# Another order of work in attention, mamba and the result scatters, and the second expert network's inputs loaded during the last mamba batch

## The diff under test

In attention VectorE takes the statistics of a later sequence ahead of the copies of the transposes, and ScalarE makes the rounded copy of the cosines one step later, between the first and the last two angles. In mamba the turns of TensorE are placed anew, two of them (X and O) split in halves; the second dt of a batch is made at the batch's own start and not at the end of the one before; one diagonal goes from ScalarE to GpSimd; the first network's results are added on GpSimd with four operations a token tile, not on VectorE with two. In the second expert network scatters and fetches alternate one by one. Buffers that both stages share hold the second network's weights, lists, identity and first four tiles of tokens; mamba's own buffers lie in the same places, and each part is loaded in the last batch once mamba is done with it.

```diff
@@ attention, VectorE
+                if st.has(3):
+                    h, n, b = st.half(3), st.turn(3), st.item(3)
+                    dve.wait_ge(xin_loaded[h], 16 * (n + 1))
+                    for t in range(TT):
+                        nc.vector.bn_stats(stats[:, t, :], xin[h][:, t, :])
...
                 if st.has(2):
                     h, n = st.half(2), st.turn(2)
...
-                if st.has(3):
-                    h, n, b = st.half(3), st.turn(3), st.item(3)
-                    dve.wait_ge(xin_loaded[h], 16 * (n + 1))
...
@@ attention, ScalarE
+                if st.has(1):
+                    angles(st, (0, 1))
+                if st.has(0):
+                    h, b = st.half(0), st.item(0)
+                    act.wait_ge(trig_in_used, 3 * b + 3)
+                    nc.scalar.activation(trig_hi[h][:, NF:2 * NF, :], trig[:, NF:2 * NF, :], ACT.Copy)\
+                        .then_inc(trig_high, 1)
+                if st.has(1):
+                    angles(st, (2, 3))
...
@@ expert network, buffers
+        else:
+            kept = ROUTE["kept"]
+            id_sb, slots, pair_row, owner = kept["ident"], kept["slots"], kept["rows"], kept["owner"]
+            w_1a = kept["w_1a"][:, :].rearrange("p (k e a r) -> p k e a r", k=KT, e=E, a=2)
...
+            xg = [kept["x"][:, HS * D * r:HS * D * (r + 1)].rearrange("p (h d) -> p h d", h=HS) for r in range(XR)]
...
-            if not first:
-                load_weights(sp)
...
@@ expert network, GpSimd
             for j in range(MT):
                 if j + 2 < MT:
                     power(j + 2)
-                if j >= 2 and not first:
-                    scatter(j - 2, 0)
-                if j + XR < MT:
-                    for h in range(HS):
+                for h in range(HS):
+                    if j >= 2 and not first:
+                        scatter(j - 2, h)
+                    if j + XR < MT:
                         fetch(j + XR, h)
-                if j >= 2 and not first:
-                    scatter(j - 2, 1)
@@ mamba, TensorE's table
     TURNS = {
         0: [("T", 0, 1), ("T", 1, 1)],
-        2: [("DU", 1, 0), ("U", 0, 1)],
+        1: [("DT", 1, 0)],
+        2: [("U", 0, 1)],
         3: [("Y", 3, -1), ("U", 1, 1)],
-        5: [("V", 0, 1)],
+        5: [("DU", 1, 0), ("V", 0, 1)],
...
-        15: [("DT", 3, 0)],
+        16: [("DT", 3, 0)],
         17: [("O", 0, -1)],
+        18: [("O", 0, -1)],
         19: [("X", 0, 1)],
-        20: [("Y", 1, 0), ("DU", 3, 0)],
+        20: [("X", 0, 1), ("Y", 1, 0), ("DU", 3, 0)],
...
-        24: [("Z", 0, 1)],
-        25: [("Z", 1, 1)],
-        26: [("DU", 0, 1)],
+        25: [("Z", 0, 1)],
+        26: [("Z", 1, 1), ("DU", 0, 1)],
         27: [("Y", 2, 0)],
-        28: [("DT", 1, 1)],
...
@@ mamba, buffers
-        win = sb("win", [P, KT, 2 * DI])
+        win = kept["w_1b"][:, 0:2 * KT * DI].rearrange("p (k e) -> p k e", k=KT)
...
@@ mamba, the DMA queue
+                if st.has(0) and st.item(0) == NB - 1:
+                    for name, part in (("slots", P), ("rows", P), ("owner", 1)):
+                        sp.dma_start(kept[name][0:part, :], ROUTE[name][0:part, :]).then_inc(listed, 16)
+                    sp.wait_ge(ex_stored, 16 * NTK)
...
+                    sp.wait_ge(z_full, CT * NB)
+                    sp.wait_ge(v_full, CT * NB)
...
             for n in range(-2, NB + 1):
                 emit(Step(n // 2, n % 2, NB))
+            sp.wait_ge(kept_loaded, 16 * (2 * KT + 7))
             sp.wait_ge(stored, 16 * NB)
@@ mamba, GpSimd
+            def add_experts(t):
...
+                for k in range(TOPK):
+                    y = ex_y[t % XC][k]
+                    nc.gpsimd.tensor_scalar(y[:, :], y[:, :], tok_w[:, t, k:k + 1], None,
+                                            ALU.mult).then_inc(ex_weighed, 1)
+                pool.wait_ge(ex_weighed, 3 * t + 2)
+                nc.gpsimd.tensor_tensor(ex_x[:, r, :], ex_y[t % XC][0][:, :], ex_x[:, r, :],
+                                        ALU.add).then_inc(ex_weighed, 1)
+                pool.wait_ge(ex_weighed, 3 * t + 3)
+                nc.gpsimd.tensor_tensor(ex_x[:, r, :], ex_y[t % XC][1][:, :], ex_x[:, r, :],
+                                        ALU.add).then_inc(ex_added, 1)
...
+                    if i == 0 and st.has(0):
+                        diagonal(st, 0, 5)
-                    if i in (10, 17) and st.has(0):
+                    if i in (3, 10, 18) and st.has(0):
                         finish_dt(st, 0, i // 8 + 1)
...
+            pool.wait_ge(stored, 16 * (NB - 1))
+            for n in range(2 * XT):
+                nc.gpsimd.indirect_dma_start(kept["x"][:, D * n:D * (n + 1)], None, out.rearrange("b s d -> (b s) d"),
+                                             bass.IndirectOffsetOnAxis(kept["slots"][:, n:n + 1], 0)).then_inc(x_kept, 16)
+            pool.wait_ge(x_kept, 16 * 2 * XT)
...
```

More of the change, by code:

```diff
@@ L311, in emit, with angles @@
             def emit(st):
-                if st.has(1):
+                def angles(st, fs):
                     b = st.item(1)
                     act.wait_ge(reduced, 5 * b)
-                    for f in range(NF):
+                    for f in fs:
                         r = f % 2
@@ L500, in expert_ffn @@
         ps_y = psum("ps_y", [P, HS, D])
[L502 to L505, removed]
+        if first:
+            r_loaded = sem("r_loaded")
+            w_loaded = sem("w_loaded")
+            up_loaded = sem("up_loaded")
+            down_loaded = sem("down_loaded")
         s_ranked, s_high, s_split, s_downed = sem("s_ranked"), sem("s_high"), sem("s_split"), sem("s_downed")
-        x_loaded = sem("x_loaded")
         consts_set = sem("consts_set")
@@ L516, in expert_ffn @@
         y_full, y_ready = sem("y_full"), sem("y_ready")
[L517 to L521, removed]
+        if first:
+            y_stored = [sem(f"y_stored{r}") for r in range(2)]
+        else:
+            y_spread = sem("y_spread")
+            x_loaded = sem("x_loaded")
+            y_got = [sem(f"y_got{g}") for g in range(NT // YG)]
+            weighed, added = sem("weighed"), sem("added")
+            stored = sem("stored")
         def load_weights(sp):
@@ L716, in expert_ffn @@
         s_2a = [sb(f"s_2a{r}", [P, FT, R]) for r in range(2)]
-        xg = [sb(f"xg{r}", [P, HS, D]) for r in range(XR)]
+        if first:
+            xg = [sb(f"xg{r}", [P, HS, D]) for r in range(XR)]
+        else:
+            xg = [kept["x"][:, HS * D * r:HS * D * (r + 1)].rearrange("p (h d) -> p h d", h=HS) for r in range(XR)]
         xn = [sb(f"xn{r}", [P, HS, D]) for r in range(2)]
@@ L788, in _ @@
             pool.wait_ge(consts_set, 1)
-            if not first:
-                pool.wait_ge(r_loaded, 64)
-            for h in range(HS):
-                fetch(0, h)
-            for h in range(HS):
-                fetch(1, h)
+            if first:
+                for j in range(2):
+                    for h in range(HS):
+                        fetch(j, h)
             power(0)
             power(1)
-            for j in range(2, XR):
-                for h in range(HS):
-                    fetch(j, h)
+            if first:
+                for j in range(2, XR):
+                    for h in range(HS):
+                        fetch(j, h)
             for j in range(MT):
@@ L822, in measure @@
                 r = j % 2
-                dve.wait_ge(x_got[j % XR], 16 * HS * (j // XR + 1))
+                if first:
+                    dve.wait_ge(x_got[j % XR], 16 * HS * (j // XR + 1))
+                elif j >= XR:
+                    dve.wait_ge(x_got[j % XR], 16 * HS * (j // XR))
                 if j >= 2:
@@ L932, in ranks_in @@
             def ranks_in(j, e):
-                if j == 0:
+                if j == 0 and first:
                     act.wait_ge(w_loaded, 16 * 2 * KT)
@@ L955, in _ @@
             ranks_in(0, e)
-            act.wait_ge(up_loaded, 64)
+            if first:
+                act.wait_ge(up_loaded, 64)
             split(0, e)
@@ L1058, in _ @@
                     down(j, 0)
+    if not first:
+        ROUTE["hold"].close()
+        held.extend(ROUTE["held"])
     nc.clear_and_free_semaphores(held)
@@ L1125, in mamba @@
     }
-    order = [turn for i in sorted(TURNS) for turn in TURNS[i]]
+    order = list(dict.fromkeys(turn for i in sorted(TURNS) for turn in TURNS[i]))
+    HALVES = {turn: [i for i in sorted(TURNS) if turn in TURNS[i]] for turn in order}
     BANK = {(kind, k): n % 2 for n, (kind, k, _) in enumerate(order)}
@@ L1131, in mamba, with keep @@
     assert len(order) % 2 == 0
+    FF = ROUTE["w1b"].shape[1]
+    ER = ROUTE["w1b"].shape[0]
+    NH = ROUTE["slots"].shape[1]
+    XT = 4
+    hold = ROUTE["hold"] = ExitStack()
+    def keep(name, shape, dt=F32):
+        return hold.enter_context(nc.sbuf_tensor("k_" + name, shape, dt))
```

(66 more changed lines are left out.)

148 lines of the change are left out of this document (78 added, 70 removed).

## The computation

```python
x = x + attention(layernorm(x))      # cos and sin of scaled Q and K, softmax, values
x = x + experts(layernorm(x))        # 2048 tokens, 2 of 8 experts each, low-rank weights
x = x + mamba(layernorm(x))          # which itself adds its own input
x = x + experts(layernorm(x))        # the same weights and routes again
...
# attention
sim = cos(theta_q) @ cos(theta_k).T + sin(theta_q) @ sin(theta_k).T
out = softmax(sim / sqrt(d)) @ V
# an expert, for the tokens routed to it
h = gelu(xr @ w1A[e].T @ w1B[e]); ye = h @ w2A[e].T @ w2B[e]
# mamba, for each time step
h = exp(dt * A) * h + dt * B * u
y = sum_over_n(h * C) + u * D
out = (y * silu(z)) @ out_proj
```

## Where the time went without the edit

| | |
|---|---|
| median of 3 runs | 2896.8 us (2893.92 to 2900.17) |
| the profiled execution | 2905.51 us, its span 2903.7 us |
| granted TensorE clock, mean | 0.949 |
| PE busy | 2515.0 us (87%) |
| VectorE (DVE) busy | 2285.2 us (79%) |
| ScalarE (ACT) busy | 1994.6 us (69%) |
| GpSimd (POOL) busy | 1852.0 us (64%) |

### Profiler output for the unedited kernel

One profiled execution on the slowest core, in us unless ns is written; L12 is line 12 of the kernel. 1 busy time (PEld: TensorE's weight loads), 2 busy tenths in 40 slices (PEclk: granted clock), 3 DMA queues, 4 the chain that ended last, 5 costly groups with the idle time before them and its releaser, 6 DMA issues. The chain is left out here.

```text
span 2903.7 us, 42331 instructions
## 1 busy us (share of the span) xinstructions
PE 2515.0 (87%) x15334; PEld 1944.6 (67%) x15334; DVE 2285.2 (79%) x2356; ACT 1994.6 (69%) x2937; POOL 1852.0 (64%) x1165
## 2 busy tenths in 40 slices
PE   5999998498788999989999989999999999974883
PEld 4878786365366767767777677777776777763552
DVE  6888884454189999999999999988888888894453
ACT  3656554165588788787887887877878879760552
POOL 1212121232279888888888898887888888884552
PEclk9999999699799999999999999999999999997897
DMA  1212110522313033032140240330302303304233
GB/s 50 66 44 65 43 58 29 124 79 72 100 51 125 28 105 128 9 127 99 34 132 26 106 125 2 117 105 14 117 25 93 118 3 108 102 2 111 67 96 121
DMA packets 143523, 219.77 MB, mean 76 GB/s; under 512 B 27108, under 2 KB 110180, under 8 KB 143332
## 3 DMA queue, kind: packets, MB, share of 16 engines
q1 hardware_dynamic: 135172, 194.97, 21.1%
q0 software_dynamic: 8160, 22.29, 2.8%
HBM read 174.69 MB, written 42.53 MB: 75 GB/s over the span
## 5 line engine op out<-in xcount | busy, mean ns | idle before, releaser
L1426 POOL TENSOR_TENSOR m_state<-m_state,m_c_all 128x1024 f32<-128x1024 f32 x512 | 1201.5, 2367 | 213.0 <-DVE m_state L1533 211.4
L1533 DVE TENSOR_TENSOR_SCAN m_state<-m_decay,m_ps_d 128x1024 f32<-128x1024 f32 x512 | 1150.7, 2272 | 78.2 <-PE m_ps_d L1853 58.2
L1594 ACT ACTIVATE m_decay<-m_dt,m_aneg 128x511 f32<-128x511 f32 x1024 | 659.2, 709 | 35.1 <-DVE m_state L1533 33.7
L1853 PEld LDWEIGHTS m_ps_d<-m_bdiag,m_duT 128*128 128x128 f32 x4096 | 508.7, 198 | 161.8 <-issue 95.4
L1853 PE MATMUL m_ps_d<-m_bdiag,m_duT 128*128 128x128 f32 x4096 | 526.9, 284 | 75.3 <-DVE m_state L1533 73.3
L1866 PE MATMUL m_ps_y<-m_ident,m_state 128*128 128x128 f32 x4096 | 526.0, 275 | 9.4 <-POOL m_state L1426 9.4
L1866 PEld LDWEIGHTS m_ps_y<-m_ident,m_state 128*128 128x128 f32 x4096 | 471.6, 143 | 83.2 <-issue 56.4
L1521 DVE TENSOR_TENSOR m_ps_d<-m_ps_u,m_b_all 128x1024 f32<-128x1024 f32 x256 | 315.4, 1232 | 34.3 <-ACT m_ps_u L1631 19.2
L1768 PE MATMUL m_ps_f<-m_hT,m_win 128*128 128x512 f32 x512 | 261.8, 637 | 47.2 <-DVE m_dt L1488 33.0
L1791 PE MATMUL m_ps_f<-m_up,m_tap 128*128 128x512 f32 x512 | 232.3, 596 | 0.0
L188 POOL TENSOR_TENSOR a_rstd<-a_var_eps,a_neg_half 128x4 f32<-128x4 f32 x16 | 16.1, 1009 | 297.6 <-DVE a_var_eps L277 297.6
(11 more groups left out here) (207 smaller groups left out, 4316.6 us busy)
## 6 DMA issues: line engine op xcount, KB each, us to landing
m_c_all<-m_bc_rows SPq DMA_DIRECT2D x128, 512.0 KB, 7.5
m_b_all<-m_bc_rows SPq DMA_DIRECT2D x64, 512.0 KB, 8.0
out<-m_xw SPq DMA_DIRECT2D x32, 512.0 KB, 2.9
a_xin<-x SPq DMA_DIRECT2D x16, 512.0 KB, 4.5
a_xres<-x SPq DMA_DIRECT2D x16, 512.0 KB, 5.3
x<-a_xout SPq DMA_DIRECT2D x16, 512.0 KB, 3.3
m_xin<-x SPq DMA_DIRECT2D x16, 512.0 KB, 4.7
m_xw<-out SPq DMA_DIRECT2D x16, 512.0 KB, 8.0
```

Source lines behind the costliest of these rows:

```text
L1426: nc.gpsimd.tensor_tensor(s, s, c_all[:, n, :, :], ALU.mult).then_inc(weighed, 1)
L1533: nc.vector.tensor_tensor_scan(state[:, r, :, :].rearrange("p n t -> p (n t)"), decay[:, r, :, :].rearrange("p n t -> p (n t)"), ps_d[i % ...
L1594: ins = nc.scalar.activation(decay[:, r, j, 1:S], dt_sb[:, c % DR, 1:S], ACT.Exp, scale=aneg[:, c, n:n + 1])
L1853: ins = nc.tensor.matmul(ps_d[1][:, j, t * P:(t + 1) * P], duT[:, c % DR, t, :], bdiag[:, n // 2, TT * j + t, :], start=True, stop=True)
```

## Expected

The prediction took the second network's start as bound by its weights and mamba as paced by VectorE; gains of 26 + 9 + 9 + 17 = 61 us gave 2836 us, between 2802 and 2868.

## Measured

Faster: a run takes 3.3% less time than it did.

The changed kernel takes 2801.3 us (2797.15 to 2807.95, 4 runs) against 2897.0 us: a ratio of 0.9672, 95% interval 0.965 to 0.9694, so about 96 us less. The profiled execution took 2807.95 us, its span 2805.5 us.

What follows compares the result with a forecast made beforehand.

Steps and rivals of the forecast that it cites:

- The second network's start: Start of the second expert network: bound by its weights; having weights, lists and first tokens already in SBUF gains 26 us.
- The estimate of 10 us for the first tile: Second expert network's start: first tile's normalisation, transposes and first matmuls, allowed 10 us, somewhat over one tile period.
- The scatters: Later in the second expert network: one fetch in each gap between scatters saves 0.75 us a tile, taken as 9 us.
- Attention: Attention: TensorE's 14.4 us wait for VectorE's output rows shrinks as statistics move ahead; 9 us gained.
- Mamba: Mamba, paced by VectorE: shorter TensorE turns and sums off VectorE may bring 35 us, 17 net after GpSimd's added work.
- The sums off VectorE: Mamba: expert sums taken off VectorE, part of the 35 us gain, with GpSimd's added work counted against it.
- The strongest slower way: Mamba: added GpSimd work delays weighted states, the four-buffer ring stalls 16 batches by 5 us each; 2955 us, slower 0.05.

## Afterwards

### Why the prediction was wrong in its size

The direction was right, and all four terms of the sum gained (the second network's start, its scatters, attention, mamba), but 61 us were forecast and 96 measured, and the time of 2801.3 us lies just below the range that began at 2802. The main cause of the outcome is three parts, each measured by undoing it alone: mamba's orders 37.2 us (2838.5 with all of them put back), the weights loaded in mamba's last batch 22.7 us (2824.0 without), the alternation of scatters and fetches 18.7 us (2820.0 without); together 78.6. Attention and the first network ended 9.9 and 6.6 us sooner in the traces, which no run undid.

- **The second network's start, 26 us forecast.** Right. The step took the weights' arrival as what the first tile waits for. The first Gelu came 62.6 us after mamba's last scan and comes 33.0 us after it, 29.6 us less; with the weights loaded late again the kernel took 2824.0 us and the Gelu came at 53.3. The estimate of 10 us for the first tile was good: from the network's first operation at 2606.5 us to the Gelu at 2616.4 it is 9.9.
- **The scatters, 9 us forecast.** The mechanism was right and the size off by two. With the old sequence alone put back the kernel took 18.7 us more, and first result to last 154.2 us and not 140.6. The step took the landing of 3.25 us as a floor for each half and feared that TensorE would not keep up. But the halves now come 3.62 and 2.73 us after each other, 6.36 us a tile, which is TensorE's pace in the first network too, where nothing is scattered; and the pair of 7.25 us that was read was a good one: tiles later in the same network took 7.2 to 10.4 us.
- **Attention, 9 us forecast.** Right: TensorE's wait for VectorE's output rows fell from 14.4 us to nothing, and the stage ended 9.9 us earlier. That was read from the traces alone; no run undid it, and none separates VectorE's earlier statistics from ScalarE's later copy of the cosines, which the same change moved.
- **Mamba, 17 us forecast as 35 less 18.** This is the step that failed: with all of mamba's orders put back the kernel took 37.2 us more, and not 17. The step took VectorE's waits for TensorE as the gain, laid to shorter TensorE turns and to the sums, and booked the diagonal that moves to GpSimd as a cost, since GpSimd was already 80 to 89% busy; ScalarE stands nowhere in it. But that diagonal is the dearest single piece of the new order: with it put back on ScalarE (and the last one at unit 3 again) the kernel took 2855.3 us, 54.0 more. ScalarE, only 69% busy over the run, is the scarce engine in the first units of a batch. It makes the decays two units ahead of the scans, and there it now has the second dt's softplus as well, with two table loads of 1.28 us; eight more copies of 0.39 us make the decays late (VectorE's waits for them in seven batches rise from 15.3 to 29.7 us) and hold TensorE's bank (11.7 to 25.3 us). The parts do not add up, because they lean on each other: the second dt at the batch's start is worth 19.0 us with the diagonal out of the way, and with the diagonal left on ScalarE the new order (2855.3 us) is worse than the old (2838.5). Halving the long turns of TensorE, which the forecast had counted on, is worth nothing on the whole (2799.6 us with whole turns: the seven batches without sums 8.4 us longer, the eight with sums 11.5 us shorter). What the diagonal alone would gain in the old order was not run.
- **The sums off VectorE** were thought to pay in full and to be eaten by GpSimd. They pay 10.6 us (2811.9 with them back on VectorE), a third of the 30 us of work that they take off VectorE. The eight batches with sums took 928.1 us before and 931.2 after: the 30 us come back as 54 us more waiting for TensorE's products and the decays (some 21 us of other waits are saved), while TensorE waits for GpSimd (23.3 us for the products with dt, 22.5 for the weighed states; 10.5 and 4.9 before). With the sums back on VectorE that waiting falls from 87.7 to 36.7 us, but the sums take 42.0 us there and the eight batches 943.4. So the sums take away the new order's gain in these batches on either engine, and what is left open is why: a place for them at which these batches would also take 110 us was not tried.
- **The strongest slower way**, that GpSimd's added work holds back the weighed states and stalls the ring by 5 us in each of the 16 batches, came in small part: TensorE's waits for the weighed states rose from 4.9 to 22.5 us over the eight batches with sums, some 2 us a batch, and in the next seven they were 1.4 us (2.3 before).
- **The first network, 0 forecast.** Its tiles follow each other every 6.36 us where they took 6.8, although its code is the same; so in every traced run of this study with the change. The granted clock is 1.00 in both. Before, TensorE stands 0.39 us in each tile before its first product and ScalarE 2.1 us before the second Gelu; the cause of it was not found.

### What to carry to other kernels

Before an operation is moved between engines, look at what each engine does in the very units where the operation stands, not at its share of the run: 2.4 us a batch, 39 us in all, on an engine 69% busy cost 54 us, because it stood in front of the decays and of a bank that TensorE needed. A new order whose parts share an engine has to be priced together, for undoing one part of it can cost more than undoing all. Weights of a later stage are loaded in the last pass of the stage before, into buffers which that stage has finished with, and a queue of dependent scatters is filled with the fetches one by one, so that each landing is covered.

### What the runs showed of the hardware

A VectorE operation whose operands all lie in SBUF can be held up by GpSimd for as long as GpSimd's own operation lasts. The timeline of the kernel before, the two halves of one token tile's sum on VectorE and the weighing that GpSimd starts between them:

```profile
1019.35 0.46 DVE L1475 SCALAR_TENSOR_TENSOR m_ex_x<-m_ex_y,m_tok_w,m_ex_x 128x256 f32<-128x256 f32 x1
...
1019.51 2.52 POOL L1426 TENSOR_TENSOR m_state<-m_state,m_c_all 128x1024 f32<-128x1024 f32 x1 [0.18 <-DVE m_state L1533]
1019.85 2.47 DVE L1478 SCALAR_TENSOR_TENSOR m_ex_x<-m_ex_y,m_tok_w,m_ex_x 128x256 f32<-128x256 f32 x1
```

The second takes 2.47 us and ends 0.3 us after GpSimd's. Of the sixteen second halves of that run eight take 2.46 or 2.47 us so, and the other eight 0.48. The Trainium skill, "SBUF — State Buffer", section on the two separate sides, says that the two engines share a pair of ports under an exclusive lock, which a VectorE operation with two SBUF inputs also takes; the trace agrees. It is why 32 sums cost VectorE 32.3 us and, with the sums put back under the new order, 42.0.

ScalarE's table loads are a large part of its work in mamba. One of the four equal groups in the kernel after, over 710 us of the batches without sums:

```profile
L1692 ACT ACT_TABLE_LOAD x26 | 33.4, 1283 | 0.5
```

The four groups make 104 loads and 133.6 us, 19% of that stretch, half of them around the logarithm of the softplus and half around the Silu. No run took them away.
